# An RWKV scan on one core: key work of later tiles placed inside the scan's steps, its square root on ScalarE, two passes on GpSimd

## The diff under test

- VectorE's keys of tile j + 2 stand in steps 6 and 7 of tile j, and their normalisation in step 1 of tile j + 1; the mixes of tile j + 3 stand in steps 0 to 4 of tile j, two passes a step. All stand between a step's outer product and its closing add.
- For tiles 2 to 4 the inverse root is a square root by ScalarE and a reciprocal by VectorE. Tiles 0 and 1 keep GpSimd's power.
- Two VectorE passes a tile, the product with k_a and the packing of b, are made by GpSimd; ScalarE writes a - 1 and -a for them.
- The low-rank projections come first in a tile's projections, and ScalarE's copies of r and v are apart from the low-rank ones.
- The bonus stands inside the steps: GpSimd's passes beside single steps, from step 4 to step 37, and VectorE's sums in steps 24, 26, 28, 30 and 34. GpSimd's products with the gate stay behind the last step.

```diff
@@ -540,34 +555,38 @@
             for j in range(NT):
                 turn(0, j)
 
-            def project_r(j):
+            def project_lora(j):
 
                 if j == 0:
                     pe.wait_ge(l_rw, 16 * 7)
                 pe.wait_ge(mix_ready, j + 1)
                 if j >= 2:
-                    pe.wait_ge(k_packed, j)
                     pe.wait_ge(rv_packed, j)
                     pe.wait_ge(lora_ready, j)
-                layer(ps(2 + pbank(j), 0, D), lambda k: mix[:, j % 2, 0, k], lambda k: w4[:, 0, k], KD)
-
-            def project_k(j):
-                layer(ps(2 + pbank(j), D, 2 * D), lambda k: mix[:, j % 2, 2, k], lambda k: w4[:, 1, k], KD)
-
-            def project_value(j):
-                layer(ps(4 + pbank(j), 0, D), lambda k: mix[:, j % 2, 3, k], lambda k: w4[:, 2, k], KD)
-
-            def project_lora(j):
                 m, b = mix[:, j % 2], 4 + pbank(j)
                 layer(ps(b, D, D + P, 64), lambda k: lora_a[:, k, 0:64], lambda k: m[:, 1, k], KD)
                 layer(ps(b, D + P, D + 2 * P, 64), lambda k: lora_a[:, k, 64:128], lambda k: m[:, 4, k], KD)\
                     .then_inc(proj_mm, 1)
 
+            def project_r(j):
+                if j >= 2:
+                    pe.wait_ge(keys_step, pk_done(j - 1))
+                    pe.wait_ge(rv_packed, j)
+                layer(ps(2 + pbank(j), 0, D), lambda k: mix[:, j % 2, 0, k], lambda k: w4[:, 0, k], KD)
+
+            def project_k(j):
+                layer(ps(2 + pbank(j), D, 2 * D), lambda k: mix[:, j % 2, 2, k], lambda k: w4[:, 1, k], KD)
+
+            def project_value(j):
+                pe.wait_ge(lora_ready, j + 1)
+                layer(ps(4 + pbank(j), 0, D), lambda k: mix[:, j % 2, 3, k], lambda k: w4[:, 2, k], KD)\
+                    .then_inc(proj_mm, 1)
+
             def project(j):
+                project_lora(j)
                 project_r(j)
                 project_k(j)
                 project_value(j)
-                project_lora(j)
 
             def lora_out(j):
                 pe.wait_ge(lora_ready, j + 1)
@@ -639,15 +658,15 @@
                 j, u = t // TPT, t % TPT
                 if j < 3:
                     if u == 0:
+                        project_lora(j + 2)
+                    elif u == 1:
                         project_r(j + 2)
-                    elif u == 1:
+                    elif u == 2:
+                        lora_out(j + 2)
+                    elif u == 3:
                         project_k(j + 2)
-                    elif u == 2:
+                    elif u == 4:
                         project_value(j + 2)
-                    elif u == 3:
-                        project_lora(j + 2)
-                    elif u == 5:
-                        lora_out(j + 2)
                 elif j == 3:
                     if u < NT:
                         gate_turn(u)
@@ -920,12 +939,16 @@
             def lora(j):
 
                 b = pbank(j)
-                act.wait_ge(proj_mm, j + 1)
+                act.wait_ge(proj_mm, lora_done(j))
                 if j >= 2:
                     act.wait_ge(z_mm, j - 1)
                 step(fn(lwT[0:64, j % 2], ps(4 + b, D, D + P, 64), ACT.Sigmoid, scale=2.0))
                 fn(laT[0:64, j % 2], ps(4 + b, D + P, D + 2 * P, 64), ACT.Copy)
                 fn(lwT[0:64, j % 2], lwT[0:64, j % 2], ACT.Copy, scale=2.0, bias=-1.0).then_inc(lora_ready, 1)
+
+            def copy_rv(j):
+                b = pbank(j)
+                act.wait_ge(proj_mm, value_done(j))
                 fn(g_tok[:, j], ps(2 + b, 0, D), ACT.Copy)
                 fn(pack[:, j, :, PR], ps(2 + b, 0, D).rearrange("p (h c) -> p h c", h=HG), ACT.Copy)
                 fn(pack[:, j, :, PV], ps(4 + b, 0, D).rearrange("p (h c) -> p h c", h=HG), ACT.Copy)\
@@ -938,16 +961,24 @@
                     act.wait_ge(k_packed, j - 1)
                 if j >= 1:
                     act.wait_ge(w_packed, j)
-                fn(a_tok[:, j % 2], ps(6 + pbank(j), D, 2 * D), ACT.Sigmoid).then_inc(a_ready, 1)
+                if j >= 1:
+                    act.wait_ge(keys_step, pk_done(j - 1))
+                step(fn(a_tok[:, j % 2], ps(6 + pbank(j), D, 2 * D), ACT.Sigmoid))
+                fn(am, a_tok[:, j % 2], ACT.Copy, bias=-1.0)
+                fn(a_tok[:, j % 2], a_tok[:, j % 2], ACT.Copy, scale=-1.0).then_inc(a_ready, 1)
                 step(fn(w_tok, ps(6 + pbank(j), 0, D), ACT.Sigmoid))
                 fn(pack[:, j, :, PW], w_tok.rearrange("p (h c) -> p h c", h=HG), ACT.Copy, scale=EXP_MINUS_HALF)\
                     .then_inc(w_packed, 1)
 
             def square_k(j):
-                act.wait_ge(kk_ready, j + 1)
+                act.wait_ge(keys_step, kk_done(j))
                 if j >= 1:
                     act.wait_ge(ss_ready, j)
                 fn(sqk, kk, ACT.Square).then_inc(sq_ready, 1)
+
+            def root_k(j):
+                act.wait_ge(ss_ready, j + 1)
+                fn(rn[:], ss[:], ACT.Sqrt).then_inc(rn_ready, 1)
 
             def scan_awb(g):
 
@@ -981,23 +1012,25 @@
 
             act.wait_ge(consts_set, 2)
             lora(0)
+            copy_rv(0)
             gates(0)
             square_k(0)
             lora(1)
+            copy_rv(1)
             gates(1)
             square_k(1)
             scan_awb(0)
             for j in range(3):
-                if j >= 1:
-                    square_k(j + 1)
                 scan_awb(2 * j + 1)
+                lora(j + 2)
+                gates(j + 2)
                 if j >= 1:
                     scan_copy(2 * j - 1)
                 scan_awb(2 * j + 2)
-                lora(j + 2)
-                gates(j + 2)
+                copy_rv(j + 2)
+                square_k(j + 2)
                 scan_copy(2 * j)
-            square_k(4)
+                root_k(j + 2)
             scan_awb(7)
             for j in range(NT - 1):
                 gate_turned(j)
@@ -1199,21 +1232,28 @@
 
             layernorm(0)
 
-            def mixes(j):
+            def mix_delta(j):
 
                 dve.wait_ge(xT_ready, j + 1)
-                now = xnT[:, :, B + j * P:B + (j + 1) * P]
                 if j >= 1:
                     dve.wait_ge(mix_ready, j)
-                step(v.tensor_tensor(delta, xnT[:, :, j * P:(j + 1) * P], now, ALU.subtract))
-                if j >= 2:
-                    dve.wait_ge(proj_mm, j - 1)
+                step(v.tensor_tensor(delta, xnT[:, :, j * P:(j + 1) * P], xnT[:, :, B + j * P:B + (j + 1) * P],
+                                     ALU.subtract))
+
+            def mix_one(j, m):
+                if j >= 2 and m == 0:
+                    dve.wait_ge(proj_mm, value_done(j - 2))
+                for k in range(KD):
+                    ins = v.scalar_tensor_tensor(mix[:, j % 2, m, k], delta[:, k],
+                                                 pvec[:, MIX + 2 * m + k:MIX + 2 * m + k + 1],
+                                                 xnT[:, k, B + j * P:B + (j + 1) * P], ALU.mult, ALU.add)
+                if m == 4:
+                    ins.then_inc(mix_ready, 1)
+
+            def mixes(j):
+                mix_delta(j)
                 for m in range(5):
-                    for k in range(KD):
-                        ins = v.scalar_tensor_tensor(mix[:, j % 2, m, k], delta[:, k],
-                                                     pvec[:, MIX + 2 * m + k:MIX + 2 * m + k + 1], now[:, k],
-                                                     ALU.mult, ALU.add)
-                ins.then_inc(mix_ready, 1)
+                    mix_one(j, m)
 
             def hc(x):
                 return x.rearrange("p (h c) -> p h c", h=HG)
@@ -1225,10 +1265,12 @@
 
                 psk = ps(2 + pbank(j), D, 2 * D)
                 dve.wait_ge(rv_packed, j + 1)
-                v.tensor_tensor(kk, psk, rows[:, KK_], ALU.mult).then_inc(kk_ready, 1)
-                dve.wait_ge(a_ready, j + 1)
-                step(v.scalar_tensor_tensor(am, a_tok[:, j % 2], -1.0, rows[:, KA_], ALU.add, ALU.mult))
-                v.scalar_tensor_tensor(pack[:, j, :, PK], hc(am), 1.0, hc(psk), ALU.add, ALU.mult)
+                if j >= 1:
+                    dve.wait_ge(keys_step, pa_done(j - 1))
+                v.tensor_tensor(kk, psk, rows[:, KK_], ALU.mult).then_inc(keys_step, 1)
+                dve.wait_ge(am_ready, j + 1)
+                v.scalar_tensor_tensor(pack[:, j, :, PK], hc(am), 1.0, hc(psk), ALU.add, ALU.mult)\
+                    .then_inc(keys_step, 1)
 
             def keys_sum(j):
                 dve.wait_ge(sq_ready, j + 1)
@@ -1237,13 +1279,33 @@
 
             def keys_norm(j):
                 dve.wait_ge(rn_ready, j + 1)
-                step(v.tensor_scalar(rn[:], rn[:], -1.0, None, ALU.mult))
-                dst = pack[:, j, :, PA]
-                step(v.tensor_tensor(dst.rearrange("p h (o c) -> p h o c", o=2), hoc(kk),
```

(174 more changed lines are left out.)

## The program it belongs to

```python
# xr, xw, xk, xv, xa = x + (x of the step before - x) * x_r, x_w, x_k, x_v, x_a
# r, k, v = xr @ W_r, xk @ W_k, xv @ W_v
# w from sigmoid(tanh(xw @ w_lora_a) @ w_lora_b + bias), a = sigmoid(xa @ a_lora_a @ a_lora_b + bias)
# kk = k * k_k, normalised per head; k = k * (1 + (a - 1) * k_a); the scan gets a_t = -kk, b_t = kk * a
def step(S, xs):
    r_t, w_t, k_t, v_t, a_t, b_t = xs
    sa = jnp.einsum('bhij,bhj->bhi', S, a_t)
    S = S * jnp.exp(w_t)[:, :, None, :] + sa[..., None] * b_t[:, :, None, :] + v_t[..., None] * k_t[:, :, None, :]
    o_t = jnp.einsum('bhij,bhj->bhi', S, r_t)
    return (S, o_t)
# afterwards: group norm of o per head, plus sum(r * k * r_k) * v per head, times a gate g, times W_o
```

## The kernel as it stood

| | before |
|---|---|
| median of 3 runs | 595.32 us |
| the profiled execution's own time | 593.29 us |
| its span in the trace | 591.5 us |
| mean granted TensorE clock | 0.831 |
| busy: TensorE matmuls | 498.7 us (84%) |
| busy: VectorE | 334.8 us (57%) |
| busy: ScalarE | 132.7 us (22%) |
| busy: GpSimd | 187.1 us (32%) |
| 84 to 160 us (scan), VectorE busy | 67.86 of 76.00 us |
| 84 to 160 us (scan), GpSimd busy | 46.47 of 76.00 us |
| 84 to 160 us (scan), ScalarE busy | 8.31 of 76.00 us |
| first pass of step 0 | starts at 55.99 us |
| closing add of step 37 | starts at 219.84 us |

### Its profile

One profiled execution on the slowest core, in us unless ns is written; L12 is line 12 of the kernel. 1 busy time (PEld: TensorE's weight loads), 2 busy tenths in 40 slices (PEclk: granted clock), 3 DMA queues, 4 the chain that ended last, 5 costly groups with the idle time before them and its releaser, 6 DMA issues. The chain is left out here.

```text
span 591.5 us, 8401 instructions
## 1 busy us (share of the span) xinstructions
PE 498.7 (84%) x2718; PEld 363.1 (61%) x2718; DVE 334.8 (57%) x1224; ACT 132.7 (22%) x379; POOL 187.1 (32%) x199
## 2 busy tenths in 40 slices
PE   4972976949859992699979699999998999999996
PEld 3651444626435562444766498898865659988885
DVE  0389898998969876955481677767513240000002
ACT  1122020200201112243213334434421311111110
POOL 0214675666656749300121233333201030000003
PEclk9986997989979996789998755555555789999999
DMA  9905603012030000830038100000000020169843
GB/s 268 395 5 124 218 14 106 2 54 71 1 109 20 1 18 14 291 137 0 0 119 308 51 7 5 6 9 6 9 1 0 1 67 12 35 225 313 283 135 98
DMA packets 36888, 52.34 MB, mean 88 GB/s; under 512 B 9441, under 2 KB 30379, under 8 KB 35860
## 3 DMA queue, kind: packets, MB, share of 16 engines
q1 hardware_dynamic: 36372, 50.55, 26.1%
q0 software_dynamic: 480, 1.31, 0.8%
HBM read 44.05 MB, written 9.90 MB: 91 GB/s over the span
## 5 line engine op out<-in xcount | busy, mean ns | idle before, releaser
L499 PE MATMUL psum<-r 128*128 128x80 f32 (+2 forms) x432 | 69.9, 319 | 0.9 <-ACT r L1035 0.7
L1580 POOL TENSOR_TENSOR sr<-r 128x512 f32<-128x512 f32 x38 | 48.7, 1283 | 62.9 <-DVE r L1270 62.9
L621 PE MATMUL psum<-r,ident 128*128 128x512 f32 x76 | 44.6, 671 | 28.0 <-DVE r L1258 27.7
L499 PEld LDWEIGHTS psum<-r 128*128 128x128 f32 (+1 forms) x432 | 57.0, 182 | 8.4 <-ACT r L1035 1.1
L1521 DVE TENSOR_TENSOR r<-r,psum 128x320 f32<-128x320 f32 x16 | 7.8, 487 | 79.2 <-ACT r L1127 79.2
L617 PE MATMUL psum<-r,ident 128*128 128x512 f32 x76 | 44.4, 668 | 9.7 <-POOL r L1568 9.7
L763 PE MATMUL psum<-r 128*128 128x38 f32 x192 | 41.2, 394 | 6.5 <-POOL r L1635 5.7
L632 PEld LDWEIGHTS psum<-sr,ident 128*128 128x128 f32 x320 | 40.3, 192 | 8.8 <-issue 7.7
L763 PEld LDWEIGHTS psum<-r 128*128 128x128 f32 x192 | 39.0, 308 | 8.2 <-POOL r L1635 6.4
L632 PE MATMUL psum<-sr,ident 128*128 128x128 f32 (+1 forms) x320 | 42.2, 277 | 0.5 <-POOL sr L1580 0.5
L1568 POOL TENSOR_TENSOR r<-r 128x512 f32<-128x512 f32 x38 | 40.9, 1077 | 2.9 <-DMA r<-r 2.9
(11 more groups left out here) (238 smaller groups left out, 903.3 us busy)
## 6 DMA issues: line engine op xcount, KB each, us to landing
r<-in_gate_up SPq DMA_DIRECT2D x8, 1024.0 KB, 6.2
r<-in_down SPq DMA_DIRECT2D x12, 512.0 KB, 8.4
packed_dram<-r SPq DMA_DIRECT2D x4, 768.0 KB, 3.2
r<-packed_dram SPq DMA_DIRECT2D x3, 768.0 KB, 5.0
xs_dram<-in_zero SPq DMA_DIRECT2D x16, 128.0 KB, 2.6
w1t<-in_gate_up SPq DMA_DIRECT2D x2, 1024.0 KB, 5.6
sr<-in_down SPq DMA_DIRECT2D x4, 512.0 KB, 7.8
w2t<-in_gate_up SPq DMA_DIRECT2D x2, 1024.0 KB, 7.1
```

Source lines behind the costliest of these rows:

```text
L499: ins = mm(dst, lhs(k), rhs(k), start=(k == 0), stop=(k == chunks - 1))
L621: mm(ps(x_bank(t), 0, ST), ident[:], decayed[t % 2], start=False, stop=True).then_inc(x_mm, 1)
L1580: g.tensor_tensor(dst, s4(state[t % 2]), along_i(tcol(t, PR)), ALU.mult).then_inc(sr_ready, 1)
```

## A guess before measuring

VectorE was taken to set the scan's pace, idle almost only ahead of the closing add; 8.2 + 3.1 + 3 - 1, about 13 us less, gave 582.5 us, with 577.5 to 588 us 8 times in 10.

## On the chip

Change in run time: -3.1%.

The changed kernel takes 575.69 us (median of 4 runs, 573.67 to 578.98) against 594.70 us (4 runs, 592.79 to 595.53). The ratio is 0.969, with a 95% interval of 0.9638 to 0.9742: 19.0 us less. The profiled execution took 578.98 us, the slowest of the four, and its span is 577.1 us. In the experiments two single runs are over 1.5% slower than the fastest of their kernel: 592.66 us with VectorE's work between the tiles, which is the profiled one (the other three have a median of 588.96 us), though its waits in steps 31 to 37, where no work was moved, are the changed kernel's within 0.01 us, and 582.00 us with two passes back on VectorE.

What follows compares the result with a forecast made beforehand.

Steps and rivals of the forecast that it cites:

- The waits, of which 3 us were to be filled by moved passes: Ahead of the scan's closing adds: moved key and mix passes fill an estimated 3 us of VectorE's 8.2 us wait for TensorE.
- Passes that leave VectorE: Tiles 2 to 4: k_a product 4.2 us, packing of b 2.5 us and negation 2.0 us go; with the reciprocal, 8.2 us less.
- a shorter negation: Tiles 2 to 4: VectorE's negation, 2.0 us, is replaced by a reciprocal put at 0.5 us without contention.
- no wait for the power: In the scan: VectorE's 3.1 us wait for GpSimd's power goes, since the root has more than a step of time.
- 1 us of contention: In the scan: 1 us set against the gains for new contention.
- No gain ahead of the scan: Ahead of the scan: no gain, a longer way through ScalarE and GpSimd against fewer VectorE passes.
- Nothing gained behind the last step: Behind the last step: the bonus is not on the path, so moving it into the scan gives nothing there.
- The way to the slower side: Scan steps: all 20 mix passes held up to 1385 ns cost 20.8 us against 14.3 gained, some 602 us; slower: 0.04.
- ScalarE's table loads off the path: In the scan: the root's table loads, 1.28 us each, fall where ScalarE is mostly idle.

## Afterwards

### Why the time fell by 19 us and not by 13

The forecast was 582.5 us, 12.8 us below the 595.32 us then on record; measured were 575.69 us against 594.70, 19.0 us less. The direction and the stage were right, the size was not, and it left the forecast's range of 577.5 to 588 us.

The main cause of the outcome: VectorE's key and mix work of later tiles left the gaps between the tiles and went into the scan's steps, ahead of the closing add. With that work alone put back between the tiles, the scan of the changed kernel took 158.90 us in place of 145.50. So 13.40 us of the scan's 18.35 us come from the place, as measured with everything else of the change already there; the same move made alone in the kernel before was not run. Almost half of the 13.40 us, 6.29 us, are TensorE's clock: with the work between the tiles and useless matmuls in the gaps the scan took 152.61 us.

In the points, "the waits" are VectorE's idle time ahead of the closing adds of the 38 steps, and "the time between" is what the steps take beside their five passes and these waits. Point by point:

- **The waits, of which 3 us were to be filled by moved passes: 7.78 us gone (14.23 to 6.45). This is the term that failed.** The forecast saw these waits as slack into which moved passes fall, and in part as GpSimd coming late. It did not ask why TensorE was late. In the gap of the kernel before, TensorE was idle for 7.92 us, its granted clock fell from 1.00 to 0.50 (2.4 to 1.2 GHz), and the first matmul of the tile took 2.07 us in place of 1.13. The gap itself made the waits of the two steps behind it, 5.76 us in all. The kernel before with 11 useless matmuls in each gap kept the clock at 1.00, lost all six waits and took 588.26 us against 595.15, with GpSimd's work where it was; so GpSimd was not their cause. That kernel's waits are 8.70 us: 5.53 of the 7.78 us go with the clock alone, and the forecast had no term for them. The other 2.25 us are near its 3 us. Not all of these are filled by moved passes: with VectorE's work back between the tiles and the rest of the change in place, the short waits in steps 1 to 23, but for the two behind each gap, were 1.02 us in place of 2.10, and 0.32 us in the changed kernel. The Trainium skill, "TensorE: Matmul & The Clock Gate", Part 1 on the clock gate, gives 1.2 GHz as the clock of an idle array and 2.4 GHz as that of a busy one; the 0.50 and 1.00 of these windows agree.
- **Passes that leave VectorE, a shorter negation and no wait for the power, less 1 us of contention, put at 10.3 us: 10.57 us less time between.** The total came out, its reading was wrong. It took the k_a product and the packing at the 1.385 and 0.828 us that they cost between the tiles, 6.7 us for six, as if the engine made the gain. With both back on VectorE, but inside the steps, the six cost 2.43 us: some 4.3 us of the 6.7 was that they had met GpSimd's passes over SBUF between the tiles, so the place again. The kernel before shows it for the same form of instruction, ahead of the scan, where GpSimd is idle, and in the gap:

```profile
41.26 0.42 DVE L1230 SCALAR_TENSOR_TENSOR r<-r,rows 128x256 f32<-128x256 f32 x1 [0.38 <-ACT r L941]
...
84.84 1.28 POOL L1580 TENSOR_TENSOR sr<-r 128x512 f32<-128x512 f32 x1 [1.07 <-DVE r L1270]
85.01 1.38 DVE L1230 SCALAR_TENSOR_TENSOR r<-r,rows 128x256 f32<-128x256 f32 x1
```

Against the gain stand the five bonus sums, which the forecast left out: each costs a step about 0.2 us where it doesn't wait anyway, and together with one normalisation they raised the time between in tile 3 from 0.09 to 1.63 us. The mix passes took 6.9 us in place of 5.4, against the 1 us set for contention. That the total still came within 0.3 us is in part luck.

- **No gain ahead of the scan: a loss, of 1.21 us in the two profiles, of which 0.82 us are the change.** From VectorE's first key pass to step 0 the kernel before took 15.54 us and the changed one 16.36 us; five executions of the changed code give 16.23 to 16.36 us there, three of the code before 15.54 or 15.55. When that first key pass starts differs by 1.80 us (40.45 to 42.25 us) between executions of the code before, so the other 0.39 us are not shown to be an effect. For tiles 0 and 1 the k_a product now goes over GpSimd, and VectorE waits for it:

```profile
43.43 0.42 DVE L1272 SCALAR_TENSOR_TENSOR r<-r,psum 128x256 f32<-128x256 f32 x1 [2.17 <-POOL r L1601]
...
49.78 0.42 DVE L1272 SCALAR_TENSOR_TENSOR r<-r,psum 128x256 f32<-128x256 f32 x1 [0.98 <-POOL r L1601]
...
57.20 0.69 DVE L1317 TENSOR_TENSOR r<-r,psum 128x512 f32<-128x512 f32 x1 [0.36 <-ACT psum L990]
```

- **Nothing gained behind the last step: 2.12 us gained.** It was right that no one waits for the bonus there. But GpSimd's bonus passes pushed its gate products to where VectorE closes the group norm, and the first four of those passes took 0.65 to 0.94 us in place of 0.42. With the bias passes alone put back behind the last step, this stretch took 18.07 us in place of 16.23. The Trainium skill, "GPSIMD Engine Reference", section 1 (Specifications), says that GpSimd shares its SBUF interfaces with VectorE and collides with VectorE instructions that have two SBUF inputs; the rows agree, up to 0.94 us in place of 0.42 us for such passes, while the scan's passes with one operand in PSUM stay at 0.69 us beside GpSimd. Where they differ is GpSimd's power: in the kernel before, ten mix passes with two operands in SBUF ran beside it (87.47 to 90.48 us) and took 2.71 us, the same as ahead of the scan with GpSimd idle.
- **The way to the slower side, mixes held up to 1385 ns each by GpSimd:** they took 383 ns each. Ahead of the closing add GpSimd has mostly finished its two products of the step: in step 9 they end at 95.90 us and the mixes start at 96.02. A collision is there, but only where a mix step has a further GpSimd pass: two mixes took 0.92 us in place of 0.61 when the packing of b ran beside them.
- **ScalarE's table loads off the path:** right. They take 1.28 us each, and in the changed kernel VectorE never waited for the root.

The sum by measured terms: +1.21 - 10.57 - 7.78 - 2.12 = -19.26 us. Against the forecast's sum of 13.3 us that is 5.96 us more: 4.78 by the waits, 2.12 behind the scan and 0.27 by the time between, less 1.21 ahead of it. What stays open: about 0.8 us of what the place gives in the time between is not traced to rows, and the low-rank projections' new order was not measured alone.

### What to carry to other kernels

A gap in a serial loop can cost more than its length: look at the granted clock behind it, as the first matmuls after it may run at half speed (2.07 us in place of 1.13 here), and the wait that they make looks like slack. Put side work into every step, at the point where VectorE waits anyway and GpSimd has just finished, rather than in one block at a tile's end. A pass that looks dear may be dear only where it stands; before it is moved to another engine, compare its duration with that of the same shape in a quiet stretch (0.42 us against 1.38 here). And before a wait is booked as slack to be filled, ask what makes the awaited engine late.

### What was not expected of the hardware

- Work that nobody uses made a kernel faster: 33 matmuls of 384 columns in three gaps, 588.26 us against 595.15 us for the kernel before, run beside it.
- A float32 matmul of 384 columns takes about 0.66 us at full clock (7.26 us for 11) and stands as two records (x22); reading each record as a matmul, I had priced it at 0.39 us.
- The untouched last 350 us of the program took 349.61 to 358.19 us from one execution to the next. Differences under some 5 us were seen in the stages and not in the medians of four runs.
